# A decoder block whose loop over eight groups is written out on every engine

**Profiler page.** One profiled execution on the slowest core, in us unless ns is written; L12 is line 12 of the kernel. 1 busy time (PEld: TensorE's weight loads), 2 busy tenths in 40 slices (PEclk: granted clock), 3 DMA queues, 4 the chain that ended last, 5 costly groups with the idle time before them and its releaser, 6 DMA issues.

```text
span 1224.1 us, 24036 instructions
## 1 busy us (share of the span) xinstructions
PE 1020.9 (83%) x8941; PEld 807.1 (66%) x8941; DVE 778.3 (64%) x1825; ACT 595.3 (49%) x1228; POOL 238.6 (19%) x237
## 2 busy tenths in 40 slices
PE   6756889978898789978899788987899778996688
PEld 5643768647685577746786476855778467874566
DVE  3347665675767666685657757576666756568354
ACT  4535636356444565366363564345643555536322
POOL 6002310043001520023100430014200232004200
PEclk9887889969899899979899798998989788997789
DMA  5300010000100010000100000000100000000000
GB/s 137 75 1 1 2 35 10 1 9 5 34 9 10 3 36 1 10 10 3 35 10 1 10 22 16 9 10 3 36 1 10 10 3 1 1 9 10 1 1 18
DMA packets 28925, 18.64 MB, mean 15 GB/s; under 512 B 7649, under 2 KB 27394, under 8 KB 28802
## 3 DMA queue, kind: packets, MB, share of 16 engines
q1 hardware_dynamic: 26914, 12.48, 3.8%
q0 software_dynamic: 1280, 4.20, 1.1%
q10 hardware_dynamic: 608, 0.27, 0.1%
HBM read 12.62 MB, written 4.19 MB: 14 GB/s over the span
## 4 chain that ended last, share of the span: by engine, by line
PE 54%; DVE 17%; issue 14%; ACT 7%; POOL 6%; SPq 1%; DMA 0%; DVEq 0%; POOLq 0%; ACTq 0%
PE banks L508 8%; PE banks L489 5%; PE banks L664 5%; PE banks L490 4%; PE banks L491 4%; PE banks L616 3%; POOL PXUT L424 3%; DVE mx L1182 3%; PE banks L640 2%; PE banks L577 2%; PE banks L746 2%; PE banks L498 2%; PE banks L627 2%; PE banks L601 2%; PE banks L704 1%
## 5 line engine op out<-in xcount | busy, mean ns | idle before, releaser
L851 ACT ACTIVATE sil<-banks,b 128x512 f32<-128x512 f32 x144 | 99.3, 690 | 212.2 <-PE banks L491 210.0
L1130 DVE SCALAR_TENSOR_TENSOR sil<-banks,b,sil 128x512 f32<-128x512 f32 x128 | 95.9, 749 | 109.3 <-ACT sil L851 93.5
L508 PEld LDWEIGHTS banks<-w,hT 128*128 128x128 f32 x1152 | 156.3, 198 | 7.8 <-issue 2.7
L508 PE MATMUL banks<-w,hT 128*128 128x128 f32 x1152 | 156.7, 280 | 0.5 <-DVE hT L1134 0.5
L844 ACT COPY M<-banks 128x512 f32<-128x512 f32 x208 | 125.0, 613 | 33.6 <-PE banks L616 18.4
L389 POOL DMA_DIRECT2D out_x<-xn x16 | 12.9, 809 | 574.7 <-DVE xn L1140 574.7
L424 POOL TENSOR_TENSOR PXUT<-PXUT,rx 128x512 f32<-128x512 f32 x96 | 97.1, 1040 | 130.6 <-DVE rx L1196 130.6
L616 PE MATMUL banks<-ident,PXUT 128*128 128x128 f32 x384 | 74.9, 348 | 30.4 <-ACT M L844 25.9
L1134 DVE TENSOR_TENSOR hT<-sil,banks 128x512 f32<-128x512 f32 x128 | 88.1, 688 | 19.1 <-DVE sil L1130 3.3
L616 PEld LDWEIGHTS banks<-ident,PXUT 128*128 128x128 f32 x384 | 54.2, 175 | 53.3 <-POOL PXUT L424 30.8
L593 PE MATMUL banks<-maskb,pick 32*64 32x512 bf16 x512 | 44.6, 503 | 46.3 <-ACT PXUT L910 27.6
(11 more groups left out here) (199 smaller groups left out, 2194.1 us busy)
## 6 DMA issues: line engine op xcount, KB each, us to landing
xin<-in_x SPq DMA_DIRECT2D x8, 512.0 KB, 3.9
cin<-in_ctx SPq DMA_DIRECT2D x8, 512.0 KB, 5.0
out_x<-xn POOLq DMA_DIRECT2D x16, 256.0 KB, 2.8
KQ<-in_L_attn_Wqkv SPq DMA_DIRECT2D x3, 512.0 KB, 5.3
KQ<-in_L_ffn_We SPq DMA_DIRECT2D x2, 512.0 KB, 4.6
KQ<-in_L_attn_Wo SPq DMA_DIRECT2D x1, 512.0 KB, 7.9
w<-in_L_ffn_We SPq DMA_DIRECT2D x1, 512.0 KB
woM<-xwT SPq DMA_DIRECT2D x16, 8.0 KB, 1.8
```

The source lines that it names most:

```text
L508: mm(ps(name)[:, P * t:P * t + P], hT[:, k % 2, P * t:P * t + P], w2[:, pair[k], :], start=(n == 0 and t == 0), stop=False, skip_group_che ...
L851: nc.scalar.activation(sil[:, k % 2, :], ps(f"H1_{k}")[:], ACT.Silu, bias=b1[:, pair[k]:pair[k] + 1]).then_inc(sil_ready, 1)
L1130: V.scalar_tensor_tensor(sil[:, k % 2, :], ps(f"H3_{k}")[:], b3[:, p:p + 1], sil[:, k % 2, :], ALU.add, ALU.mult).then_inc(hid_ready, 1)
```

**Old kernel.**

| what | value |
|---|---|
| time, median of 3 | 1222.4 us |
| time of the profiled execution | 1225.67 us |
| its span | 1224.1 us, 24036 instructions |
| PE (matmul) busy | 1020.9 us, 83% |
| DVE (VectorE) busy | 778.3 us, 64% |
| ACT (ScalarE) busy | 595.3 us, 49% |
| POOL (GpSimd) busy | 238.6 us, 19% |
| granted clock of TensorE, mean | 0.899 |
| chain that ended last | PE 54%, DVE 17%, issue 14%, ACT 7%, POOL 6% |
| instruction queues q8 and q14 | 1.38 MB and 0.32 MB |

**Task.**

```python
x = x + agent_attention(layernorm(x), Wqkv, Wo, bo)     # 16 heads of 64; 8 agents, each the mean of 8 queries
x = x + cross_attention(layernorm(x), ctx, Wq, Wk, Wv, Wo)   # 16 heads of 8, causal
x = x + moe(layernorm(x), ...)   # 16 experts, 64 wide, in 4 groups: best 2 groups, best 2 experts; 2 shared experts
```

**Modification.** On PE, ACT, DVE and POOL the loop over the seven middle passes becomes a Python loop, so each engine's program holds all of them, with constants for counts and addresses; SyncE's loop over the loads of groups 1 to 7 likewise. The order of the work and the waits on each engine stay.

```diff
         def run(eng, both):
             both(None, 0)
-            with eng.Fori(0, GROUPS - 1) as e:
+            for e in range(GROUPS - 1):
                 both(e, e + 1)
             both(GROUPS - 1, None)
...
-            with sp.Fori(1, GROUPS) as g:
+            for g in range(1, GROUPS):
                 sp.wait_ge(xr_ready, g)
-                sp.dma_start(xin[:], x_v[bass.ds(g, 1)].rearrange("a p t d -> (a p) t d")).then_inc(x_loaded, 16)
+                sp.dma_start(xin[:], x_v[g]).then_inc(x_loaded, 16)
                 sp.wait_ge(ctxT_ready, 2 * g)
-                sp.dma_start(cin[:], c_v[bass.ds(g, 1)].rearrange("a p t d -> (a p) t d")).then_inc(c_loaded, 16)
+                sp.dma_start(cin[:], c_v[g]).then_inc(c_loaded, 16)
...
             def store(e, c):
                 pool.wait_ge(out_ready, CHUNKS * e + c + 1)
-                dst = o_v[e] if isinstance(e, int) else o_v[bass.ds(e, 1)].rearrange("a p t d -> (a p) t d")
-                pool.dma_start(dst[:, QT * c:QT * c + QT, :], xo[:, QT * c:QT * c + QT, :]).then_inc(stored, 16)
+                pool.dma_start(o_v[e][:, QT * c:QT * c + QT, :], xo[:, QT * c:QT * c + QT, :]).then_inc(stored, 16)
```

**After the run.** Run time went down by 1.5%.

The kernel with the loop written out took 1205.89 us (median of 4 runs, 1204.41 to 1206.19) against 1220.8 us before, run beside it and earlier (1215.59 to 1223.07): a ratio of 0.9854, with a 95% interval of 0.9821 to 0.9887. That is 14.9 us less by the medians. The profiled execution took 1206.19 us, its span is 1204.5 us against 1224.1 us, with a mean granted clock of 0.905 against 0.899. The lines are numbered one lower than before.

A forecast was written before the change was run, and what follows sets the result against it. The prediction saw removable time in stops of about 3 us at each of six jumps back; six seams give 6 x 1.7 = 10 us to 18 us, 13 taken: 1209 us, 1201 to 1218 in 8 cases of 10.

The forecast's parts named there:

- six stops at the jumps back: At the seam between loop passes, PE's transposes waited 18.1 us and VectorE's second residual add 17.5 us, about 3 us per jump.
- The register counts cost little: Constants for register wait counts seem worth little: the combine-spread matmul's weight load waits 0.30 us inside the loop, 0.29 outside.
- Not all of the 3 us come back: At the second seam, transposes ending at 426.13 could end near 424.4, half a microsecond after GpSimd: a gain of 1.7 us.
- the lower bound: Low end of the gain over six seams: 6 x 1.7 = 10 us, from the second seam's transposes after GpSimd's multiplies.
- 13 us between 10 and 18 us: Gain taken for six seams; VectorE's norm, starting 2.8 us earlier, was said to help beyond the 1.7 us each.
- The chain of waits runs through PE's stop at all six: At all six jumps back, the chain of waits passes through PE's stall, about 3 us for each jump.
- The way to slower: New straight code stalls mid-group, two 3 us stalls in each of seven groups: 42 us less 18, 1246 us; slower 0.06.
- reading of the traffic: Instruction queues move 1.70 MB, more than one body copy needs, so the loop refetches each pass; traffic should not grow.

**Why the prediction was right.**

The prediction was 1209 us, 13 us less than before, from the end of six stops at the jumps back; measured were 1205.89 us, 14.9 us less.

The main cause is the taken jump back. Six times VectorE stood 2.8 to 3.1 us between its branch and its next instruction, and PE's branch lasted 3.3 to 4.0 us where the one that leaves the loop lasts 83 ns. With the loop gone the six seams (a seam is the stretch around a jump back, from the first residual add of a group's cross-attention to its second layer norm) shrank from 88.17 to 72.63 us together. These 15.5 us are about the measured gain, and most of the 19.6 us between the two profiled executions. That it is the stop at the jump, and not the loop or its registers, was shown by keeping both: with only a hint at the head of every pass, an instruction named BRANCH_PREFETCH_HINT in the trace, the kernel took 1207.64 us, beside 1224.2 us without it. At every jump of the kernel before, PE's branch ends 1.35 to 1.47 us after a packet of queue q8 has landed, which starts only 0.9 to 1.3 us after the branch does. That this packet brings the instructions behind the jump is the author's reading; its contents are not in the trace.

"The register counts cost little" was right. The prediction had this from one matmul's weight load, whose gap is 0.30 us in the loop and 0.29 us outside; after the change the same gaps take 3.3 us in 11 and 4.4 us in 15, unchanged. The kernel with the hint still does all 2093 register operations and took 0.9 us more, by the medians, than a kernel run beside it that has neither register counts nor jumps back (1206.72 us, a loop of one trip for each pass).

"Not all of the 3 us come back" was right as well. At the one seam that the prediction read, 1.7 us were forecast and 1.62 us measured: PE's idle of 2.94 us lay beside GpSimd's 4.05 us of multiplies, on whose results PE had to wait anyway, so only what PE still had to do after them counted.

The term of the sum that was mis-sized is the lower bound, six times that seam's 1.7 us. That seam was the cheapest of the six, and the only one where the granted clock stayed at 1.00. In the other five the clock fell to 0.50 for 3.4 us soon after PE had stood still, and they lost 2.4 to 3.1 us each; some 5.8 of the 15.5 us came in this way. The prediction has no term for the clock. Its choice of 13 us between 10 and 18 us was made for another reason, VectorE's earlier norm, so that it came within 2 us is in part luck. With the loop on PE alone the clock halved in all six seams and nothing was gained: 1223.77 us beside 1224.2 us.

"The chain of waits runs through PE's stop at all six" was true, but hid that VectorE's stop beside it would have set the time next. With PE alone written out and VectorE still in a loop, the kernel took 1215.39 us, only half of the gain, since VectorE's late norm then set the seam (13.4 us instead of 12.1 us).

The way to slower, straight code that waits for its instructions in mid-group, did not come about: all six seams last 12.1 us, the passes 139.6 to 140.5 us, and the instruction queues move less, 1.40 MB instead of 1.70 MB. The prediction's reading of the traffic holds for that kernel: queue q8 moved 11 packets of 16 KB in each of the six passes from the first to the last branch of the loop, and q14 moved 5 of 8 KB, where the straight code, which holds every pass once, has 8 or 9 and 3 or 4 a pass.

**What to carry to other kernels.**

Look up the branch of a hardware loop in the trace and the idle time of each engine behind it. Here a taken jump cost the two engines with the longest passes a stop, and the stop on PE hid the one on VectorE: take it away on all engines, by writing the loop out or by a hint for the jump, before judging the gain. Count the stop only as far as it isn't covered by another engine's work on the same path, and read every seam rather than one, since the clock can make them unequal (13.73 us at a clock of 1.00, 14.51 to 15.15 us where it fell to 0.50). Don't take the share of "issue" in the chain for the gain: with register counts it stayed at 15% in a kernel that had lost nearly all the cost of its stops.

**What the runs showed of the hardware.**

- A taken jump back stopped PE for 3.3 to 4.0 us and DVE for 2.8 to 3.1 us, in passes of 2325 and 402 records; ACT and POOL, with 221 and 43, went on after 0.16 to 0.28 us.
- Both engines went on 1.3 to 1.5 us after a packet of an instruction queue (q8 for PE, q14 for DVE) had landed, which started 0.9 to 1.3 us after the branch.
- The hint at the head of the pass cut the stop to 0.26 to 0.30 us on DVE, and queue q14 then moved no packet through all six jumps. On PE the branch still took 1.9 to 2.4 us in five jumps of six, and ended 1.35 to 1.53 us after the landing of a packet that started 0.35 to 0.50 us before it. Why it starts no earlier was not tried.
- A stop of 2.6 to 3.3 us on PE was followed by 3.4 us at a granted clock of 0.50 in 11 of the 12 seams of the two kernels with PE in an unhinted loop, and in none of the 24 of the four other kernels. The one seam without it had a stop of 2.94 us, so the length of the stop did not alone decide. Idle times of 1.4 to 1.8 us on PE, those with the hint, were not followed by a lower clock in the seam.
- The looped kernel's instruction traffic, 1.70 MB, was larger than that of the straight one, 1.40 MB, though both run the same passes: 84 packets of 16 KB against 71 on q8, 39 of 8 KB against 30 on q14.
